# Silu on ScalarE, a copied shared output, and interleaved projections in the Silu mixtures of an eight-core tower

### What does this kernel compute?

```python
# block 0: 16 routed experts (top 4 of 4 groups) and one shared expert, hidden 128
up = silu(einsum('td,edh->teh', xt, Wu) + bu)
gt = einsum('td,edh->teh', xt, Wg) + bg
y = einsum('teh,ehd->td', up * gt * w_full[:, :, None], Wd) + w_full @ bd
y = y + (silu(xt @ sWu + sbu) * (xt @ sWg + sbg)) @ sWd + sbd
h = h + y
# block 1: 8 routed experts (top 2) and one shared expert, hidden 128, no biases
h1, h3 = einsum('td,eid->tei', x2, w1), einsum('td,eid->tei', x2, w3)
y = einsum('tei,edi,te->td', silu(h1) * h3, w2, cw)
h = h + y + silu(x2 @ sw1.T) * (x2 @ sw3.T) @ sw2.T
```

### What does the change do?

In the first two mixtures ScalarE now computes Silu itself, with the bias of the first mixture in the same instruction; the tanh instruction and VectorE's (tanh + 1) product go, and one VectorE multiply forms the activation. Two small activations of a dummy tile are put around each of these mixtures' units: one with Silu behind the gate's exponential, one with Exp behind the last unit. In the second mixture, the shared expert's output is copied by ScalarE into `h_odd`, where VectorE had added it to `h`; even experts go to `h_odd` and odd ones to `h` there, and the activation of a unit comes before the additions of an older one. In the first mixture, the second projections of units 1 and 2 stand between the wide passes of units 3 and 4. The counts of some semaphores are adapted.

```diff
 RING = 25600
 H_BANKS, Y_BANKS, LAG, ACT_BUFS = 3, (3, 4, 5, 6), 2, 3
-FIRST_BETWEEN, LAST_BETWEEN = (9, 3, LAG, LAG), (0, 2, 13, 7)
+FIRST_BETWEEN, LAST_BETWEEN = (3, 3, LAG, LAG), (4, 2, 13, 7)
 UNITS_OF = []
 _at = _experts = _bias = 0
...
         act_ready = sem("act_ready")
         y_psum, y_added = sem("y_psum"), sem("y_added")
+        shared_copied = sem("shared_copied")
         mean_ready = sem("mean_ready")
         factors_of_rstd = sem("factors_of_rstd")
...
         def added_through(L, e):
 
-            before = sum(m["n"] - 1 + m["bias"] + (m["per_unit"] > 1) for m in MOE[:L])
-            return before + e + 1 + (MOE[L]["bias"] and e > b2_after(L))
+            before = sum(m["n"] - 1 + m["bias"] + (m["per_unit"] > 1) - copied_first(i) for i, m in enumerate(MOE[:L]))
+            return before + e + 1 - copied_first(L) + (MOE[L]["bias"] and e > b2_after(L))
+
+        def copied_first(L):
+
+            return L == 1
 
         def put_off(L, u):
...
                     if k == 0:
                         pe.wait_ge(act_ready, U + 1)
-                    if b == 0 and e >= len(Y_BANKS):
+                    if b == 0 and e == len(Y_BANKS) and copied_first(L):
+                        pe.wait_ge(shared_copied, 1)
+                    elif b == 0 and e >= len(Y_BANKS):
 
                         pe.wait_ge(y_added, added_through(L, e - len(Y_BANKS)))
...
 
                         sc_.wait_ge(act_ready, U - 1)
-                    for half, (to, ready) in enumerate(((gate, gate_biased), (lin, lin_biased))):
+                    for half, (to, ready) in enumerate(((gate, th_ready if L == 0 else gate_biased), (lin, lin_biased))):
                         for j in range(x["h"]):
                             c = x["bias_at"] + half * x["h"] + j
                             last = act_(to[:, f, j * T:(j + 1) * T], hidden_psum(U, half)[:, j * T:(j + 1) * T],
-                                        ACT.Identity, bias=bias_of[:, c:c + 1])
+                                        ACT.Silu if L == 0 and half == 0 else ACT.Identity, bias=bias_of[:, c:c + 1])
                         last.then_inc(ready, 1)
 
...
                     if L == 0:
                         add_bias(u)
-                        sc_.wait_ge(gate_biased, biased_through(L, u))
-                        act_(th[:, f, 0:w], gate[:, f, 0:w], ACT.Tanh, scale=0.5).then_inc(th_ready, 1)
                     elif m["kind"] == "silu":
                         sc_.wait_ge(h_psum, U + 1)
                         if U >= 2:
 
-                            sc_.wait_ge(gated_ready, U - 1)
-                        act_(th[:, f, 0:w], hidden_psum(U, 0), ACT.Tanh, scale=0.5).then_inc(th_ready, 1)
+                            sc_.wait_ge(act_ready, U - 1)
+                        act_(gate[:, f, 0:w], hidden_psum(U, 0), ACT.Silu).then_inc(th_ready, 1)
                     elif m["kind"] == "swiglu":
                         add_bias(u)
                         sc_.wait_ge(gate_min, u + 1)
-                        sc_.wait_ge(gated_ready, U - 1)
+                        if u >= 2:
+                            sc_.wait_ge(gated_ready, u - 1)
                         act_(th[:, f, 0:w], gate[:, f, 0:w], ACT.Tanh, scale=0.5 * 1.702).then_inc(th_ready, 1)
                     else:
...
 
                 gate_exp()
+                if m["kind"] == "silu":
+                    act_(table[0:T, :], filler[0:T, 0:2], ACT.Silu)
                 sc_.wait_ge(bias_loaded, 16)
                 for u in range(m["units"]):
...
                         act_(cwT[0:m["n"], :], ps[0:m["n"], G_BANK, 0:T], ACT.Copy).then_inc(cwT_ready, 1)
                     functions(u)
+                    if copied_first(L) and u == m["units"] - 1:
+                        sc_.wait_ge(y_psum, m["e0"] + 1)
+                        act_(h_odd[0:T, :], y_of(L, 0), ACT.Copy).then_inc(shared_copied, 1)
+                    if m["kind"] == "silu" and u == m["units"] - 1:
+                        act_(table[0:T, :], filler[0:T, 0:2], ACT.Exp)
                     if L == 2 and 0 <= u - FOLD_FROM < TAPS - TAPS_V:
                         fold_tap(u - FOLD_FROM)
...
                         dve.wait_ge(act_ready, U - 1)
                     if m["kind"] == "swiglu":
-                        dve.wait_ge(gate_biased, biased_through(L, u))
+                        dve.wait_ge(gate_biased, u + 1)
                         ts(gate[:, f, 0:w], gate[:, f, 0:w], 7.0, None, ALU.min).then_inc(gate_min, 1)
                         if put_off(L, u - 1):
...
                         ts(lin[:, f, 0:w], lin[:, f, 0:w], 7.0, -7.0, ALU.min, ALU.max).then_inc(lin_clipped, 1)
                     dve.wait_ge(th_ready, U + 1)
-                    other = gate[:, f, 0:w] if m["bias"] else hidden_psum(U, 0)
-                    stt(out=gated[:, f, 0:w], in0=th[:, f, 0:w], scalar=1.0, in1=other,
-                        op0=ALU.add, op1=ALU.mult).then_inc(gated_ready, 1)
+                    if m["kind"] == "swiglu":
+                        stt(out=gated[:, f, 0:w], in0=th[:, f, 0:w], scalar=1.0, in1=gate[:, f, 0:w],
+                            op0=ALU.add, op1=ALU.mult).then_inc(gated_ready, 1)
                     if U >= ACT_BUFS:
 
                         dve.wait_ge(y_psum, UNITS_OF[U - ACT_BUFS]["done"])
-                    dve.wait_ge(gated_ready, U + 1)
                     if m["kind"] == "swiglu":
+                        dve.wait_ge(gated_ready, u + 1)
                         dve.wait_ge(lin_clipped, u + 1)
                         last = stt(out=a, in0=lin[:, f, 0:w], scalar=1.0, in1=gated[:, f, 0:w], op0=ALU.add, op1=ALU.mult)
...
                         if m["bias"]:
                             dve.wait_ge(lin_biased, biased_through(L, u))
-                        last = stt(out=a, in0=gated[:, f, 0:w], scalar=0.5,
-                                   in1=lin[:, f, 0:w] if m["bias"] else hidden_psum(U, 1), op0=ALU.mult, op1=ALU.mult)
+                        last = tt(a, gate[:, f, 0:w], lin[:, f, 0:w] if m["bias"] else hidden_psum(U, 1), ALU.mult)
                     last.then_inc(act_ready, 1)
 
...
                         c = (cwh if m["kind"] == "swiglu" else cw)[0:T, e:e + 1]
                         last = e == m["n"] - 1
-                        apart = two_sums(L)
-                        if apart and e == 1:
+                        apart, copied = two_sums(L), copied_first(L)
+                        if copied and e == 0:
+                            continue
+                        if apart and e == 1 and not copied:
                             ts(h_odd[0:T, :], y_of(L, e), c, None, ALU.mult).then_inc(y_added, 1)
                             continue
-                        if e == 0:
+                        if e == copied:
                             dve.wait_ge(h_saved, n + 1)
+                        elif copied and e == 2:
+                            dve.wait_ge(shared_copied, 1)
                         elif apart and not (m["bias"] and e == b2_after(L) + 1):
                             dve.wait_ge(y_added, added_through(L, e - 2))
                         else:
                             dve.wait_ge(y_added, added_through(L, e) - 1)
-                        to = h_odd if apart and e % 2 else h
+                        to = h_odd if apart and e % 2 != copied else h
                         stt(out=to[0:T, :], in0=y_of(L, e), scalar=c, in1=to[0:T, :], op0=ALU.mult,
                             op1=ALU.add).then_inc(h_saved if last and not apart else y_added, 1)
...
 
                 for u in range(m["units"] + LAG):
-                    if u >= LAG and m["kind"] == "silu":
+                    if u >= LAG and L == 0:
                         weighed(u - LAG)
                     if u < m["units"] and m["kind"] != "relu":
                         activations(u)
-                    if u >= LAG and m["kind"] != "silu" and not put_off(L, u):
+                    if u >= LAG and L > 0 and not put_off(L, u):
                         weighed(u - LAG)
 
```

### Where does the old version spend its time?

One profiled execution on the slowest core, in us unless ns is written; L12 is line 12 of the kernel. 1 busy time (PEld: TensorE's weight loads), 2 busy tenths in 40 slices (PEclk: granted clock), 3 DMA queues, 4 the chain that ended last, 5 costly groups with the idle time before them and its releaser, 6 DMA issues.

```text
span 173.8 us, 3651 instructions; the slowest of 8 cores (171.7 to 173.8 us)
## 1 busy us (share of the span) xinstructions
PE 167.0 (96%) x1352; PEld 148.9 (86%) x1352; DVE 91.3 (53%) x352; ACT 66.9 (38%) x275; POOL 2.7 (2%) x12
## 2 busy tenths in 40 slices
PE   7899999999999999999999999999999999999993
PEld 4569879997669779879999999999788699999992
DVE  2046756669665885876555555557777621110010
ACT  3023228642321013226546565869212225334330
POOL 5000000000000000000000000000000000000000
PEclk9999999999999999999999999999999999999999
DMA  6899999999999999800179999998520000000000
GB/s 149 228 322 318 341 334 324 344 324 318 366 341 332 332 359 323 293 13 4 37 282 251 294 324 335 362 324 307 190 112 0 2 4 0 4 0 2 0 4 12
DMA packets 6138, 35.69 MB, mean 205 GB/s; under 512 B 676, under 2 KB 1128, under 8 KB 5096
## 3 DMA queue, kind: packets, MB, share of 16 engines
q1 hardware_dynamic: 6120, 35.45, 62.2%
HBM read 35.39 MB, written 0.05 MB: 204 GB/s over the span
## 4 chain that ended last, share of the span: by engine, by line
PE 79%; DVE 12%; DMA 3%; issue 2%; ACT 1%; SPq 0%; DVEq 0%
PE ps L645 22%; PE ps L607 21%; PE ps L649 14%; DMA shared<-patches_dram 3%; PE ps L371 3%; PE ps L567 2%; DVE st L916 2%; PE ps L440 2%; PE ps L463 2%; PE ps L483 2%; PE ps L376 1%; DVE h L1209 1%; DVE xhat L910 1%; PE ps L414 1%; PE ps L385 1%
## 5 line engine op out<-in xcount | busy, mean ns | idle before, releaser
L645 PEld LDWEIGHTS ps<-xm,ring 128*128 128x128 f32 x392 | 55.3, 191 | 2.1
L645 PE MATMUL ps<-xm,ring 128*128 128x68 f32 x392 | 55.2, 263 | 0.0
L607 PE MATMUL ps<-ring,actT 128*68 128x192 f32 x244 | 53.2, 327 | 0.4 <-DVE actT L1189 0.3
L607 PEld LDWEIGHTS ps<-ring,actT 128*68 128x68 f32 x244 | 28.1, 141 | 3.2 <-DVE actT L1189 1.1
L376 PE MATMUL ps<-filler 128*128 128x256 bf16 x203 | 28.4, 286 | 1.6 <-POOL filler L865 1.1
L649 PE MATMUL ps<-xlow,ring 128*128 128x136 f32 x196 | 29.0, 286 | 0.0
L376 PEld LDWEIGHTS ps<-filler 128*128 128x128 bf16 x203 | 20.2, 104 | 6.5 <-DVE mv L917 1.9
L649 PEld LDWEIGHTS ps<-xlow,ring 128*128 128x128 f32 x196 | 25.1, 191 | 0.1
L800 ACT ACTIVATE gate<-ps,bias_of 128x68 f32<-128x68 f32 x65 | 15.9, 315 | 18.5 <-PE ps L645 18.1
L1209 DVE SCALAR_TENSOR_TENSOR h<-ps,cw,h 68x192 f32<-68x192 f32 x22 | 9.0, 409 | 25.1 <-PE ps L607 25.1
L828 ACT ACTIVATE actT<-ps,bias_of 128x68 f32<-128x68 f32 x48 | 10.8, 324 | 14.7 <-PE ps L645 14.6
(11 more groups left out here) (201 smaller groups left out, 162.4 us busy)
## 6 DMA issues: line engine op xcount, KB each, us to landing
ring<-W_dram SPq DMA_DIRECT2D x24, 864.0 KB, 24.5
ring<-W_dram SPq DMA_DIRECT2D x8, 1152.0 KB, 9.0
p_l<-p_l_dram SPq DMA_DIRECT2D x1, 955.0 KB, 11.0
p_l<-p_l_dram SPq DMA_DIRECT2D x1, 905.0 KB, 28.3
shared<-patches_dram SPq DMA_DIRECT2D x2, 390.0 KB, 4.6
p_l<-p_l_dram SPq DMA_DIRECT2D x1, 595.0 KB, 7.9
ring<-W_dram SPq DMA_DIRECT2D x1, 576.0 KB, 19.9
p_m<-p_m_dram SPq DMA_DIRECT2D x1, 368.0 KB, 8.9
```

What stands on the lines that cost most here:

```text
L607: last = pe.matmul(y_of(L, e), actT[:, U % ACT_BUFS, k * T:(k + 1) * T], wd[k], start=(b == 0), stop=(b == m["down"] - 1))
L645: last = pe.matmul(hid[:, i * T:(i + 1) * T], wu[i], xm[:, :], start=(at == 0), stop=(at == n_up - 1))
```

### How fast was the old version?

| | before |
|---|---|
| median time | 174.56 us |
| profiled execution, its own time | 175.63 us |
| span of its slowest core (all cores) | 173.8 us (171.7 to 173.8) |
| granted clock, all cores | 1.0 |
| TensorE busy | 167.0 us, 96% |
| VectorE busy | 91.3 us, 53% |
| ScalarE busy | 66.9 us, 38% |
| TensorE on the chain of waits | 79% |
| VectorE on the chain of waits | 12% |

### What happened to the run time?

The edit saved 0.7% of the run time.

The changed kernel takes 173.43 us (median of 10 runs, 173.23 to 174.35) where the kernel before took 174.93 us beside it (10 runs): a ratio of 0.993, 95% interval 0.9907 to 0.9953. It is faster by about 1.2 us by the ratio (0.8 to 1.6 by the interval) and by 1.5 by the two medians.

What follows compares the result with a forecast made beforehand. TensorE was taken to set the pace until each Silu mixture's last first projection, then VectorE's additions. Gains of 0.34 + 0.2 + 0.5, about 1.0 us of 174.56, gave 173.5 us, between 172.6 and 174.5.

Steps and rivals of the forecast that it cites:

- Interleaving, 0.34 us saved on TensorE's path: First mixture: two middle units take the third mixture's order of wide passes, 1.12 instead of 1.29 us each; 0.34 us gained.
- The first mixture's tail, 0.2 us: End of first mixture: the last unit's 0.28 us product leaves VectorE's queue; 0.2 us counted, additions running closer behind TensorE.
- The second mixture's tail, 0.5 us: End of second mixture: 0.35 us product goes, one 0.32 us addition becomes a ScalarE copy; 0.5 of 0.67 us counted.
- filler matmuls: Behind the second mixture's last second projection: matmuls expected to end about 0.1 us after the normalised row would be ready.
- Table loads, nothing: ScalarE, two added loads of 1.28 us per Silu mixture, behind the gate's exponential and in the idle tail; counted as nothing.
- The rival, a table load at every change between Silu and the biased Identity: ScalarE: two loads per unit, about 3.9 us against TensorE's 2.96, so 184 us; slower by over 1% given 0.06.

### Why was the prediction right, and where its terms were wrong?

The prediction was 173.5 us, a gain of about 1.0; measured were 173.43 us, a ratio of 0.993 (0.9907 to 0.9953), and 1.22 us by stages, a stage being the time from the transposes that open a mixture to those that follow it. The time agrees more closely than the gain: the kernel before took 174.93 us in that comparison, not the 174.56 that the prediction started from. The main cause is that ScalarE's Silu takes the (tanh + 1) product out of VectorE's queue at the end of both mixtures, where VectorE sets the pace: Silu alone shortens the first mixture from 21.83 to 21.44 us (0.39) and the second from 13.59 to 13.35 (0.24, in a run in which one VectorE step was 0.21 us longer than its neighbours for an unknown reason; 0.45 by estimate without it). With the other parts of the change the gains are 0.56 and 0.66 us: in the first mixture the interleaved order, in the second ScalarE's copy of the shared expert's output and the new order, in which the last unit's activation comes ahead of the first unit's additions. By itself, without Silu, the interleaved order makes the first mixture 0.55 us longer. Copy and new order without Silu left the second at 13.61, but that run too has a step 0.21 us too long, so it is not shown that they would gain nothing.

- **Interleaving, 0.34 us saved on TensorE's path: this step failed.** It took what second projections between the wide passes of another unit save on TensorE for a gain of its own at the end. With the order undone in the changed kernel the first mixture took 21.44 instead of 21.27 us, so it is worth 0.17; with the order alone in the kernel before, 22.38 instead of 21.83. TensorE does come about 0.25 us earlier to the last second projections in both cases. But a unit with another's second projections between its passes ends its own first projection later, so its activation comes later, right ahead of VectorE's last additions. With tanh, product and multiply that put off the first of these additions by 0.80 us against TensorE, with Silu and one multiply by 0.08.
 Why the passes themselves get shorter is argued, not shown by a run: twelve wide passes in one block took 1.29 us, 107 ns each, with their weight loads starting 0.11 us apart, and with second projections between them 1.12. The Trainium skill, TensorE: Matmul & The Clock Gate, section LDWEIGHTS, gives the load of a stationary operand as its columns over 1.2 in ns, 107 ns for 128 columns, and the trace agrees: the block of wide passes runs at the pace of its weight loads.
- **The first mixture's tail, 0.2 us: mis-sized, measured 0.39.** The prediction took the product's busy time, 0.28 us, and cut it for additions that would run closer behind TensorE. The queue that VectorE works off from the first of the last additions to the join of the two sums fell from 3.32 to 2.94 us with Silu, by 0.38: the step from the product's start to that of the multiply that depends on it (40.57 to 40.95 in the trace of the kernel before). No step of that queue became longer for waiting on TensorE.
- **The second mixture's tail, 0.5 us: close to the measured 0.66, but put together wrongly.** It credited the product with 0.35 and the copy with 0.32, as parts that add up, and took off 0.17 for additions that start later and for filler matmuls that would end 0.1 us late. Measured, VectorE's queue fell by 1.05 us (3.80 to 2.75): the product's step, the copied addition's, and also the last multiply's, which moved into the time in which VectorE waits for the first outputs. Against that its first addition came 0.38 us later behind TensorE. The parts share that delay, so they don't add up: with the copy alone taken away the stage was 0.52 us longer, with the first unit's additions alone put back ahead of the last activation 0.26, with tanh and product alone put back 0.68, of which 0.22 and 0.21 in the first and the last are again one long step. The fillers cost nothing that can be seen: from the join to the next transposes it was 2.27 us, before and after.
- **Table loads, nothing: right.** They lasted 1.28 us each, four more than before. TensorE reached the last second projections of the first mixture 15.70 us behind the opening transposes with the loads (Silu alone) and 15.71 without (the kernel before), those of the second 7.01 us behind them with the loads (the whole change) and 6.99 without. In the first mixture the first unit's activation was ready at 29.60 us, a microsecond before its second projections began at 30.62.
- **The rival, a table load at every change between Silu and the biased Identity, did not occur.** The changed kernel has five loads in all, two per Silu mixture and the one at the start. The Trainium skill, ScalarE: Activation LUTs, section Table sets, says that cheap functions, identity among them, are in every set; the trace agrees.

So two steps that erred in opposite directions gave 0.54 us for the first mixture where 0.56 were measured: that agreement is luck.

### What carries over to other kernels?

Where an engine works through a queue behind the last producer, price an instruction that goes by the step from its start to the next one's start, not by its busy time, and ask of each remaining instruction whether it can move into the wait ahead of the queue. A denser order on the leading engine is not a gain by itself: look at which activation it delays, and whether that one stands right ahead of the queue that sets the end. Here, cheap activation and dense order belonged together: the dense order gained 0.17 us with Silu and lost 0.55 without it.

### What did the runs show of the hardware that was not expected?

- Two dependent VectorE instructions of 0.28 and 0.30 us busy stood 0.38 us apart from start to start, two of 0.35 and 0.37 us 0.46; additions that alternate between two sums followed each other every 0.33 us although each was busy for 0.40.
- In three runs (the changed kernel without the copy, with tanh and product back in the second mixture, and with Silu but neither copy nor new order there) one step between two additions took 0.54 or 0.55 us. In two of them the trace shows TensorE waiting for a bank just before. In the third, with Silu alone, it shows no such wait, so the wait is not needed for the long step. The trace names no reason for it, and no run tested one.
- A switch of the activation table cost ScalarE the 1.28 us of the load and no more that the trace shows: the load began 0.02 us after the instruction before it ended, and the next activation began 0.01 us after the load. The Trainium skill, ScalarE: Activation LUTs, section What ACT_TABLE_LOAD costs, has the same 1283 ns and adds a drain of about 1380 ns for every switch to a different set; the measurement decides, and no such drain shows here.
